# Attention scores from two scaled float16 parts, two heads in the halves of the rows, in fills two banks wide

**Profile.** The page is one execution under the profiler, slowest core; times in us unless marked ns, Lnnn a source line. Parts: engine busy times, 40 slices in busy tenths (PEclk is TensorE's granted clock), DMA queues, the critical chain, the costliest instruction groups (busy, mean ns, idle before and its releaser), DMA issues. The chain is left out here.

```text
span 504.3 us, 8255 instructions
## 1 busy us (share of the span) xinstructions
PE 441.6 (88%) x2519; PEld 251.6 (50%) x2534; DVE 317.9 (63%) x573; ACT 233.0 (46%) x394; POOL 139.4 (28%) x181
## 2 busy tenths in 40 slices
PE   1889858849999999999987997999999999999980
PEld 1677646633454454454433443545555645555550
DVE  5856998999877877787724498642222375222236
ACT  2578656300766766766674246522222524222222
POOL 0813785879333333432432012100000100000000
PEclk9899979885999999999999997999999999999996
DMA  8966784453635435336035000000000002000002
GB/s 294 414 219 251 240 300 152 111 93 60 123 66 103 87 65 113 76 66 119 5 101 193 1 1 0 1 0 0 0 0 0 1 0 85 0 0 0 0 0 84
DMA packets 28054, 43.16 MB, mean 86 GB/s; under 512 B 4096, under 2 KB 22528, under 8 KB 25984
## 3 DMA queue, kind: packets, MB, share of 16 engines
q1 hardware_dynamic: 28032, 42.89, 29.5%
HBM read 34.36 MB, written 8.39 MB: 85 GB/s over the span
## 5 line engine op out<-in xcount | busy, mean ns | idle before, releaser
L773 DVE TENSOR_REDUCE mx<-s 128x1 f32<-128x512 f32 (+3 forms) x176 | 105.8, 636 | 22.9 <-PE s L668 22.4
L742 ACT ACTIVATE probs<-s 128x512 f32<-128x512 f32 (+1 forms) x176 | 93.4, 553 | 48.6 <-PE s L685 46.3
L1149 DVE SCALAR_TENSOR_TENSOR hid<-up_ps,us_n,silu 128x512 f32<-128x512 f32 x32 | 24.0, 751 | 82.9 <-PE up_ps L952 82.3
L665 PE MATMUL s<-w_sb 96*128 96x512 bf16 (+3 forms) x256 | 68.0, 321 | 7.5 <-PEq L122 6.4
L685 PE MATMUL s<-w_sb 98*128 98x512 bf16 (+3 forms) x256 | 62.9, 300 | 4.4 <-ACT probs L742 1.9
L952 PE MATMUL gate_ps<-x2T,gate_t 128*128 128x512 f16 x256 | 62.5, 388 | 1.9 <-ACT x2T L983 1.9
L952 PE MATMUL up_ps<-x2T,up_t 128*128 128x512 f16 x256 | 60.5, 379 | 0.0
L934 PE MATMUL down_ps<-w_sb,hidH 128*128 (+1 forms) x128 | 56.2, 439 | 2.4 <-DVE hidL L1152 2.4
L360 PE MATMUL proj<-xT,w_sb 128*128 128x512 f32 x192 | 48.3, 413 | 7.7 <-DVE rest L482 5.5
L934 PE MATMUL down_ps<-w_sb,hidL 128*128 (+1 forms) x128 | 50.6, 396 | 0.0
L1034 ACT ACTIVATE hidH<-hid 128x512 fp32r<-128x512 f32 x32 | 20.2, 632 | 63.0 <-DVE hid L1149 63.0
(11 more groups left out here) (105 smaller groups left out, 584.1 us busy)
## 6 DMA issues: line engine op xcount, KB each, us to landing
raw<-in_gateT SPq DMA_DIRECT2D x4, 1024.0 KB, 12.6
raw<-in_downT SPq DMA_DIRECT2D x4, 1024.0 KB, 10.8
q_parts<-parts SPq DMA_DIRECT2D x24, 128.0 KB
k_parts<-parts SPq DMA_DIRECT2D x24, 128.0 KB
w_sb<-q_parts SPq DMA_DIRECT2D x16, 192.0 KB, 3.2
w_sb<-k_parts SPq DMA_DIRECT2D x16, 192.0 KB, 3.8
v_sb<-in_x SPq DMA_DIRECT2D x8, 256.0 KB, 6.2
raw<-in_upT SPq DMA_DIRECT2D x2, 1024.0 KB, 10.6
```

Of the source, the lines that this page charges most:

```text
L665: pe.matmul(bank[:, h, :], qs(s)[0:ROWS, h0 + h, (r - 1) * P:r * P], ks(s)[0:ROWS, h0 + h, 0:r * P], start=True, stop=False, skip_group_ch ...
L742: act.activation(probs[k][:, h0:h0 + heads, :], s2[u % BANKS][:, 0:heads * r * P].rearrange("p (h t) -> p h t", h=heads), ACT.Exp, scale=f ...
L773: dve.tensor_reduce(maxima[:, h0:h0 + heads, r - 1], s1[u % BANKS][:, 0:heads * r * P].rearrange("p (h t) -> p h t", h=heads), AX.X, ALU.m ...
L1149: dve.scalar_tensor_tensor(out=hid[:, a, :], in0=u_ps[a][:, :], scalar=us_n[:, bass.ds(ht, 1)], in1=silu[:, a, :], op0=ALU.mult, op1=ALU.m ...
```

**Old kernel.**

| What | Value |
|---|---|
| time, median of 3 runs | 511.9 us (509.91 to 512.73) |
| profiled execution's span | 504.3 us |
| PE busy | 441.6 us (88%) |
| DVE busy | 317.9 us (63%) |
| ACT busy | 233.0 us (46%) |
| POOL busy | 139.4 us (28%) |
| TENSOR_REDUCE of the maxima, 176 instructions | 105.8 us |
| exponentials, 176 instructions | 93.4 us |

**Computes.**

```python
q = (x @ Wq.T + bq)    # 32 heads of 16 columns, k and v alike; x is layer-normed
scores = einsum('bhqd,bhkd->bhqk', q, k) / sqrt(16)
att = softmax(where(causal, scores, -inf))
out = einsum('bhqk,bhkd->bhqd', att, v) @ Wo.T + bo
x = x + layernorm(out)
x = x + layernorm(ffn(layernorm(x)))
```

**Change tried.** q and k are scaled by a power of two worked out on the chip from sums of squares, and each is split into two float16 parts. A score is then three products of 16 rows, 48 rows in all, so two heads stand side by side: one in rows 0 to 63, one in rows 64 to 127. Each pair of matmuls writes the two banks of one fill; a group has six fills for the maxima and five for the exponentials, and both kinds take turns in three buffers of two banks. The causal mask of the scores is added by four matmuls of 64 rows for each fill, where it was one of 128 rows. The exponentials go into two buffers, so the products with the values stand a step later. The third part of q and k falls away with its ScalarE copy; sums of squares, the unit and scaled biases are added to the first stage. The rows of k that multiply the maximum are set by eight memsets ahead of the first load. The loop is written out.

```diff
-RUNS = ((0, 0, 3), (0, 1, 2), (0, 2, 1))
+PRODUCTS = 3
...
-    q_parts = nc.dram_tensor("q_parts", [H, 3 * HD, TOK], BF16, kind="Internal").ap()
+    q_parts = nc.dram_tensor("q_parts", [H, 2 * HD, TOK], F16, kind="Internal").ap()
...
+                    if n in (0, 2):
+                        bound_sum(n // 2)
...
                 def high_part(n, kind, c):
                     act.wait_ge(s_proj, n + 1)
+                    act.wait_ge(s_unit, "qk".index(kind) + 1)
...
-                def mid_part(n):
-                    act.wait_ge(s_rest, n + 1)
-                    act.activation(parts[:, n % PB, 1, :], rest[:, n % RB, :], ACT.Copy).then_inc(s_mid, 1)
+                def square_sums(m):
+                    act.wait_ge(s_small, 80)
+                    wait(act, s_sq, 2 * m)
+                    act.activation(junk[:, :], raw_buffer("qk"[m]), ACT.Square, accum_out=squares[:, m, 0:1]).then_inc(s_sq, 1)
...
+                    if n == NQK:
+                        pool.wait_ge(s_proj, NQK)
+                        pool.wait_ge(s_low, NQK)
+                        for s in range(SLOTS):
+                            for a in range(2):
+                                pool.memset(ks(s)[HALF * a + HALF // 2:HALF * (a + 1), :, :], SHIFT_UNIT).then_inc(a_kones, 1)
+                        pool.wait_ge(a_kones, 2 * SLOTS)
...
-            s1 = [ps(f"s1_{i}", [P, L], F32, ph) for i in range(3)]
-            s2 = [ps(f"s2_{i}", [P, L], F32, ph) for i in range(3)]
+            BANKS = 3
+            pair_ps = [ps(f"pair{i}", [P, 2, L], F32, ph) for i in range(BANKS)]
...
+            MAXES = ((3, (0,)), (3, (1,)), (2, (0,)), (2, (1,)), (1, (0, 1)), (0, (0, 1)))
+            SHIFTED = (((0, 0, 0),), ((0, 1, 0),), ((1, 0, 0), (3, 0, 3 * P)), ((1, 1, 0), (3, 1, 3 * P)), ((2, 0, 0), (2, 1, 2 * P)))
...
+            for n in range(STEPS):
+                for u in range(FM):
+                    if n < NG:
+                        order.append(("max", n, u))
+                    if 2 <= n < NG + 2 and u < FS:
+                        order.append(("exp", n - 2, u))
...
+                def scores(g, u):
...
+                    wait_bank(pe, "max", g, u)
+                    for i, j in enumerate(pairs):
+                        for a in range(2):
+                            rows = slice(HALF * a, HALF * a + ROWS)
+                            pe.matmul(bank[:, a, i * w:(i + 1) * w], qs(s)[rows, j, r * P:w], ks(s)[rows, j, 0:w],
+                                      start=True, stop=False, skip_group_check=True)
+
+                    n = len(pairs)
+                    for e in range(2):
+                        for a in range(2):
+                            rows = slice(HALF * a, HALF * (a + 1))
+                            tri = bank[:, a, 0:n * w].rearrange("p (j t) -> p j t", j=n)[:, :, r * P:w]
+                            mm = pe.matmul(tri, diag[rows, e, :], later_keys[rows, e, 0:n, :], start=False, stop=e == 1,
+                                           skip_group_check=True)
+                    mm.then_inc(a_s1, 1)
...
+                for n in range(STEPS):
+                    for u in range(FM):
+                        if n < NG:
+                            scores(n, u)
+                        if 2 <= n < NG + 2 and u < FS:
+                            shifted(n - 2, u)
+                        if 3 <= n < NG + 3 and u in (0, 1, 2):
+                            products(n - 3, ((0,), (1,), (2, 3))[u])
...
+                        if u == 5 and 3 <= n < NG + 3:
+
+                            g = n - 3
+                            pe.wait_ge(a_oev, g + 1)
+                            pe.wait_ge(a_nml, min(n, NG))
+                            wait(pe, a_norm, g)
```

More of the change, by code:

```diff
@@ L16 @@
 EPS = 1e-5
-MASKED = -1e30
 RSQRT_MAGIC = float(0x5F3759DF)
 THRESH_FACTOR = 0.7
-RUNS = ((0, 0, 3), (0, 1, 2), (0, 2, 1))
+PRODUCTS = 3
+SHIFT_UNIT = 2.0 ** 14
+MASK_UNIT = 2.0 ** 15
+MASK_FILL = -65504.0
+EXP_TOP = 202.0
+EXP_INV = 52.0
+ONE_EXP = 8388608.0
 def wait(eng, sem, value):
@@ L81, in sandwich_block, with load_operands @@
         w_sb = sb("w_sb", [P, 2, 2, KT, D], F32R)
-        operands = w_sb[:, :, :, :, :].bitcast(BF16).rearrange("p a b k d -> p (a b k d)").rearrange(
-            "p (s o h t) -> p s o h t", s=SLOTS, o=2, h=GH)
+        operands = w_sb[:, 1, :, :, :].bitcast(F16).rearrange("p b k d -> p (b k d)").rearrange(
+            "p (s o j t) -> p s o j t", s=SLOTS, o=2, j=PAIRS)
         def qs(s):
-            return operands[:, (s + 2) % SLOTS, 0, :, :]
+            return operands[:, s, 0, :, :]
         def ks(s):
-            return operands[:, (s + 2) % SLOTS, 1, :, :]
+            return operands[:, s, 1, :, :]
         a_load = [sem(f"parts_loaded{i}") for i in range(SLOTS)]
[L93 to L102, removed]
+        LOADS = 8
+        def load_operands(sp, g):
+            s = g % SLOTS
+            h0 = 8 * (g // 4) + 4 * (g % 2)
+            t0 = (g % 4 // 2) * L
+            for a in range(2):
+                for dst, src, at, first, n in ((qs(s), q_parts, 0, 0, 2), (qs(s), q_parts, 2 * HD, 0, 1),
+                                               (ks(s), k_parts, 0, 0, 1), (ks(s), k_parts, HD, 0, 2)):
+                    rows = src[h0:h0 + GH, first * HD:(first + n) * HD, t0:t0 + L].rearrange("(j a) r t -> a r j t", a=2)
+                    sp.dma_start(dst[HALF * a + at:HALF * a + at + n * HD, :, :], rows[a]).then_inc(a_load[s], 16)
         def rsqrt_steps(eng, link, var, y, tmp):
@@ L132, in sandwich_block @@
             RB = 3
-            rest = sb("rest", [P, RB, L], F32, ph)
+            full = sb("full", [P, RB, L], F32, ph)
             PB = 4
-            parts = sb("parts", [P, PB, 3, L], BF16, ph)
+            parts = sb("parts", [P, PB, 2, L], F16, ph)
+            squares = sb("squares", [P, 2, 2], F32, ph)
+            bound = sb("bound", [P, 2], F32, ph)
+            top = sb("top", [P, 2], F32, ph)
+            unit = sb("unit", [P, 2], F32, ph)
+            inverse = sb("inverse", [P, 2], F32, ph)
+            bias = sb("bias", [P, 2, KT], F32, ph)
             CH = 4
@@ L150, in sandwich_block @@
             abs_total = ps("abs_total", [P, CH], F32, ph)
+            square_total = abs_total
             s_x = [sem(f"x_loaded{t}") for t in range(TT)]
@@ L229, in load_raw @@
                             sp.wait_ge(s_wL, "qkv".index(before) + 1)
+                            if before != "v":
+                                sp.wait_ge(s_sq, 2 * "qk".index(before) + 1)
                         else:
@@ L255, in _ @@
                     sp.wait_ge(s_low, n + 1)
-                    for part in range(3):
-                        row = HD * (part if kind == "q" else 2 - part)
+                    for part in range(2):
+                        row = HD * part
                         dst = (q_parts if kind == "q" else k_parts)[8 * c:8 * c + 8, row:row + HD, b * L:(b + 1) * L]
@@ L349, in _ @@
                     pe.wait_ge(s_xL, LT * (b + 1))
-                    wait(pe, s_rest, min(n - 3, NQK))
+                    wait(pe, s_full, min(n - 3, NQK))
                     wait(pe, s_vev, n - 3 - NQK)
@@ L519, in sandwich_block @@
         with ph:
-            tick_p = sb("tick_p", [P, 1 + LT * SLOTS], F32, ph)
             mx = sb("mx", [P, 2, GH * LT], F32, ph)
-            nm = sb("nm", [GH * LT, 2, 2, P], BF16, ph)
-            probs = [sb(f"probs{k}", [P, GH, L - k * P], F32, ph) for k in range(LT)]
+            nm = sb("nm", [GH * LT, 2, 2, P], F16, ph)
+            FS = 5
+            probs = sb("probs", [P, 2, FS, 2, L], F32, ph)
             vals = sb("vals", [P, 2, LT, GH, 2 * HD], F32, ph)
@@ L550, in sandwich_block, with bank_of, wait_bank, mrows_placed @@
             a_norm = sem("group_normalised")
[L554 to L581, removed]
+            MAXES = ((3, (0,)), (3, (1,)), (2, (0,)), (2, (1,)), (1, (0, 1)), (0, (0, 1)))
+            SHIFTED = (((0, 0, 0),), ((0, 1, 0),), ((1, 0, 0), (3, 0, 3 * P)), ((1, 1, 0), (3, 1, 3 * P)), ((2, 0, 0), (2, 1, 2 * P)))
+            FM = len(MAXES)
+            SELECTS = 4
+            PVS = 3
+            STEPS = NG + 5
+            order = []
+            for n in range(STEPS):
[4 more added lines that the diff above has]
+                        order.append(("exp", n - 2, u))
+            place = {f: i for i, f in enumerate(order)}
+            def bank_of(kind, g, u):
+                return pair_ps[place[kind, g, u] % BANKS]
+            def wait_bank(pe, kind, g, u):
+                i = place[kind, g, u] - BANKS
+                if i >= 0:
+                    before, bg, bu = order[i]
+                    if before == "max":
+                        pe.wait_ge(a_max, FM * bg + bu + 1)
+                    else:
+                        pe.wait_ge(a_exp, FS * bg + bu + 1)
+            def mrows_placed(g):
+                return 16 * 4 * (g // SLOTS + 1)
             block = ph.enter_context(nc.Block())
@@ L586, in _ @@
```

(172 more changed lines are left out.)

206 lines of the change are left out of this document (102 added, 104 removed).

**Predicted.** TensorE was taken to set the pace in the attention, with VectorE coming into play after the change. From 511.9 us, 7 came off for the attention and 1.5 was added for the first stage: about 506 us, range 491 to 524.

**After the run.** The kernel now needs 15.7% more time.

The changed kernel takes 590.3 us (587.4 to 595.0, four runs) where the kernel before takes 512.1: the ratio is 1.157, with an interval of 1.151 to 1.162. It is slower by 78 us. The profiled execution took 595.0 us with a span of 593.2.

The account below looks back on a forecast made before the run.

Parts of the forecast that it names:

- walked through one step: Attention: one step, with shared buffers and TensorE in order, was put at about 8.8 us, 0.5 less than before.
- the 1.5 that was forecast: Attention, TensorE per group: about 2 us less for score columns side by side, about 0.5 given back for mask matmuls.
- 7.0 and 6.5 had been worked out: Attention, VectorE reductions per group: eleven fills cost 7.0 us, six wider ones 6.5, from a line through measured reductions.
- Halves of the rows side by side: Attention scores: two matmuls on different row halves assumed to overlap, taking half the score columns off TensorE; no row showed it.
- The first stage, given as 1 to 2 us longer: Before the attention: 1 to 2 us more, from the unit's chain and from memsets (7.37 us before) ahead of GpSimd's comparison.
- The chain of the unit: First stage: claimed to delay the first parts, within the 1 to 2 us added there; no size of its own.
- The way to the other side: Attention: halves don't overlap, or short weight loads and shared buffers hold TensorE; step 9.9 us, whole about 522; slower 0.34.
- the gain that was forecast for the attention: Attention: 0.5 us less a step, 7 us less over 14 full steps.

**Why the prediction was wrong.**

The prediction was 506 us, 1 per cent faster; the kernel took 590.3, 15.7 per cent slower (interval 15.1 to 16.2).

**The main cause.** In every step of the attention TensorE waits about 2.6 us for the rows with the negative maximum, and behind each wait its granted clock is at the lower level for some 6 us. The chain that makes those rows ends after the fifth of six fills, 1.2 us before the first shifted scores of the next step want them, and four transfers carry them, where in the kernel before it ended 4.3 us ahead and two were enough. With that chain moved forward and the normalising put ahead of it, all work kept, the kernel took 515.4 us: 74.9 of the 78 us. The step fell from 13.66 to 8.22 us: 2.62 of wait, 2.33 of slower clock in the same matmuls, 0.47 of the transposes behind the chain. And the kernel before, with its rows made late too, took 534.8 us with two transfers, and 582.4 with four, at a step of 13.67: in that form the late chain alone cost some 23 us, and the second pair of transfers some 48 more.

**The step that failed.** The prediction walked through one step of TensorE, VectorE and ScalarE, with the order of the fills, and got 8.8 us. It counted the second part of the maximum as something that the transposes of the sums wait for, and left out the transfer behind it: the deadline by which rows must land. The order of the program and the trace of before held all that was needed (when the part is done, how long transfers take, when the matmul that reads them starts). The rest of the walk held: with the rows early a step takes 8.22 us, 0.6 less than walked. TensorE's busy time in a step fell from 9.13 to 7.60 us there, the 1.5 that was forecast (2 off for the scores, 0.5 back for the mask). The reductions fell from 6.6 to 6.1 us a group (105.8 and 98.0 us over 16), where 7.0 and 6.5 had been worked out: the saving of 0.5 was right.

**Halves of the rows side by side: right.** Two matmuls of 512 columns on 48 rows each take 0.39 us together at full clock, with the next work 0.23 us behind, as long as one of 96 rows took before (387 ns). The Trainium skill, "TensorE: Matmul & The Clock Gate", section "Why this matters for your kernels", says that matmuls with few rows run side by side when their operands start in different groups of rows; the trace agrees, 0.39 us for two.

**The first stage, given as 1 to 2 us longer: mis-sized.** The attention starts 18.1 us later than before in the trace of the changed kernel, and 13.5 in that of the kernel with early rows, which has the same first stage. The chain of the unit (the power of two that scales q and k) was reckoned far too short: the total of the squares stands in TensorE's order right behind the first projection and needs a bound that VectorE makes only after the norm of the second half, so TensorE stops for 9.3 us and ScalarE for 10.0. With the unit as a constant and the sums of squares left out, 8.4 us went from the changed kernel and 13.1 us from the one with early rows. The memsets of the rows that multiply the maximum took 10.79 us, not 7.37, and VectorE waits 6.6 us for the comparison behind them. With the unit as a constant the attention still starts 5.8 to 6.0 us later than before; how much of that is the memsets' is open, since that wait was not taken away by itself.

**The way to the other side** was named as rows that don't overlap or shared buffers, at 522 us. Neither happened: in the same three buffers, at a clock of 1.00, the step is shorter than before. The clock was not thought of at all. The trace shows that it falls behind the wait, not through the lighter work: the same light work without the wait runs at 1.00, and the heavier form before, with waits of 1.86 to 1.98 us, falls to 0.5 in eleven of twelve full steps. The Trainium skill, "TensorE: Matmul & The Clock Gate", section "HAM oscillation — how this bites in real kernels", tells of a kernel that waits for a transfer in each tile and starts each tile at the lower clock; this trace agrees, with the clock at 0.50 in the windows behind each wait and TensorE fully busy in them.

**The sum, as it came out.** Early rows and a constant unit together give 502.3 us, 1.5 per cent under the kernel before (interval 1.1 to 2.0). So the gain that was forecast for the attention is there, and larger than forecast (9.32 to 8.22 us a step); the late rows cost 75 us on top of it, and the first stage 13.5 to 18, of which the unit's chain is 8 to 13. The 1.1 us a step over 14 full steps give 15 back, and 75 and 13.5 to 18 lost less 15 gained make 73 to 78 us, for the 78 measured.

**What to carry to other kernels.**

When a pipeline is cut into fewer, larger pieces, check every chain that leaves the engines: note when its last compute step ends, add the measured time of its transfers, and compare with the start of the instruction that reads them; a chain that keeps its place in the order of pieces can lose its slack. A wait of TensorE that returns in each step is priced with the slower matmuls behind it, not by its length alone. And a small reduction in the order of a busy engine costs as long as its slowest input is away, so put it where that input has long been ready.

**What the hardware showed that was not expected.**

In the changed kernel a wait of about 2.6 us in each step of 13.66 us put the granted clock to the lower level each time, with about 2.3 us lost in the matmuls behind it. In the old form waits of 1.86 to 1.98 us for the transfer did so in eleven of twelve full steps, and two neighbouring steps behind waits of 1.86 us took 12.11 us with the clock at 1.00 and 13.58 with the clock fallen. With waits of 0.4 to 0.6 us in steps of some 10.7 us the clock stayed at 1.00; in the same run one wait of 2.01 us lost it and one of 2.04 did not. So the length of the wait by itself doesn't decide whether the clock falls, and what else does stays open. An extra pair of transfers that lengthened the wait by 1.4 us lengthened the step by 2.9 us (10.77 to 13.67).

Eight memsets on 32 partitions of 1,024 float16 each took 10.79 us on GpSimd, 1.35 us each.
